# A four-part layer kernel: key weights of all router options loaded early and selected by one-hot factors, peer weighting moved between engines, fewer branches

## The edit

In the peer loop the threshold of the picked cells becomes a Relu with a scale and a bias on ScalarE (`mask`), and its product with the exponentials a GpSimd instruction (`chosen`); the order of work within a step changes on TensorE (`back` ahead of the next neighbour sum), ScalarE and GpSimd. The branches of the first seven `gin_end` calls become one (`gin_large`). The key weights of all three options are loaded before the router. Its small arithmetic is done on all 128 partitions, so that each partition holds the three one-hot factors, and the weights are multiplied and added into `wA`. The key and query products go in three stretches of 417, 417 and 416 columns, one 128-row block at a time, over four PSUM banks, in place of ten tiles of 125. The other weights of the option are still loaded after the selection.

```diff
-REPLACED = -3.0e38
-TAKEN = -1.0e38
+REPLACED = -1.5 * 2.0 ** 125
+MASK_SCALE = -(2.0 ** -125)
+THIRDS = [(0, 417), (417, 834), (834, NODES)]
+UNITS = len(THIRDS) * FC
...
-        psKQ = [cols(1), cols(3)]
+        KQ_BANKS = (1, 2, 3, 4)
+        def unit(u):
+            lo, hi = THIRDS[u // FC]
+            return ps[:, KQ_BANKS[u % FC], 0:hi - lo], u % FC, slice(lo, hi)
...
 # SyncE
             sp.dma_start(rw1, w_view(a["rw1"])).then_inc(router_in, 16)
+            sp.dma_start(wA[:, :, :], w_view(a["wk0"])).then_inc(wk_in, 16)
+            sp.wait_ge(f_simS, 2 * TILES + FREE)
+            for i in (1, 2):
+                sp.dma_start(wk_option[i], w_view(a[f"wk{i}"])).then_inc(wk_in, 16)
...
-                    repeated(wA, "wk", wk_in)
                     sp.wait_ge(n_dense, TILES)
                     sp.dma_start(wC[:, :, :], w_view(a[f"wq{i}"])).then_inc(wq_in, 16)
-                    repeated(wB, "wv", wv_in)
+                    sp.wait_ge(wk_set, FC)
+                    repeated(wB, "wv", [wv_in] * FC)
...
 # GpSimd
+            def chosen(t, k):
+                hs = slice(4 * k, 4 * k + 4)
+                g.wait_ge(p_mask, 2 * t + k + 1)
+                g.wait_ge(p_exp, 2 * t + k + 1 + FREE)
+                nc.gpsimd.tensor_tensor(left[0:ROWS, hs, :], left[0:ROWS, hs, :], grid[0:ROWS, hs, :], ALU.mult
+                                        ).then_inc(p_weight, 1)
 # order in a step, before: pair_scores x2, coefficients(t-3), gelu_end, shift, gelu_tile, residual2,
 #   gelu_half, lower_rows x2, norm_scale, inv_std, norm_low
 # after: pair_scores x2, gelu_end, shift, chosen 0, gelu_tile, chosen 1, residual2, lower_rows x2,
 #   gelu_half, norm_scale, inv_std, coefficients(t-2), norm_low
...
 # ScalarE
+            def mask(t, k):
+                hs = slice(4 * k, 4 * k + 4)
+                act.wait_ge(p_pick, picked(t, 3, k))
+                nc.scalar.activation(left[0:ROWS, hs, :], left[0:ROWS, hs, :], ACT.Relu, scale=MASK_SCALE,
+                                     bias=nhalf[0:ROWS, 0:1]).then_inc(p_mask, 1)
 # order in a step, before: exps 0, queries_S, rows_T, exps 1, sims 0, hidden, sims 1, up_S, tanh,
 #   chosen_exps, diagonals, norm_high, front, weights_S
 # after: queries_S, exps 0, rows_T, sims 0, exps 1, hidden, mask 0, sims 1, mask 1, chosen_exps, tanh,
 #   up_S, diagonals, norm_high, weights_S, front
...
+            act.wait_ge(wk_in, 16 * 3)
+            act.wait_ge(r_one, 1)
+            for f in range(FC):
+                nc.scalar.mul(wA[:, f, :], wA[:, f, :], rt[:, 29:30]).then_inc(wk_scaled, 1)
...
 # VectorE
-            def chosen(t, k):
-                hs = slice(4 * k, 4 * k + 4)
-                v.wait_ge(p_pick, picked(t, 3, k))
-                v.wait_ge(p_exp, 2 * t + k + 1 + FREE)
-                nc.vector.scalar_tensor_tensor(left[0:ROWS, hs, :], left[0:ROWS, hs, :], TAKEN, grid[0:ROWS, hs, :],
-                                               ALU.is_le, ALU.mult).then_inc(p_weight, 1)
 # inv_sums(t - 2) comes after the third top stage, not after the fourth
...
+            nc.vector.tensor_scalar(rt[:, 29:30], rt[:, 24:25], -1.0, 1.0, ALU.mult, ALU.add).then_inc(r_one, 1)
...
+            for f in range(FC):
+                for i in (1, 2):
+                    n_kv = KV_OPTS[i]
+                    if i == 1:
+                        v.wait_ge(wk_scaled, f + 1)
+                    else:
+                        v.wait_ge(wk_part, f + 1)
+                    reps = HEADS // n_kv
+                    w = wA[:, f, :].rearrange("p (k r d) -> p r k d", r=reps, d=DHEAD)
+                    o = wk_option[i][:, f, :].rearrange("p (k d) -> p k d", d=DHEAD)
+                    part, done = rt[:, 29 + i:30 + i], wk_part if i == 1 else wk_set
+                    # one instruction for option 2 (o broadcast), two for option 1:
+                    nc.vector.scalar_tensor_tensor(w[:, r, :, :], o, part, w[:, r, :, :], ALU.mult, ALU.add)
...
 # TensorE
+            def gin_large(tiles):
+                with pe.If(large == 1):
+                    pe.wait_ge(ln3_done, TILES + FREE)
+                    for t in tiles:
+                        ...
             def gin_end(t):
                 for f in range(FC):
-                    sum_term(t, f, TILES - 1, 0, adj_h)
-                with pe.If(large == 1):
-                    ...
-                for f in range(FC):
-                    last = sum_term(t, f, TILES - 1, 1, adj_h, stop=f == FC - 1)
+                    for i in range(2):
+                        last = sum_term(t, f, TILES - 1, i, adj_h, stop=f == FC - 1 and i == 1)
...
                     gin_part(6, range(9))
+                    gin_large(range(EARLY))
                 if there(t):
                     sage_dense(t)
+                if there(t - 2):
+                    back(t - 2)
                 if more:
                     sage_sum(t + 1)
                 ...
                 if there(t):
                     front_rows(t)
-                if there(t - 2):
-                    back(t - 2)
...
-            mm(psE[0:1, 4:7], hidr[:, :], rw2[:, :], start=True, stop=True).then_inc(r_logit, 1)
+            mm(psE[:, 4:7], hidr[:, 0:1].broadcast_to([128, 128]), rw2[:, :], start=True, stop=True).then_inc(r_logit, 1)
...
-            pe.wait_ge(wk_in, 16 * FC)
-            for t in range(TILES):
-                if t >= 2:
-                    pe.wait_ge(k_low, t - 1 + FREE)
-                to_cols(psKQ[t % 2], wA, tile_of_x4(t)).then_inc(k_k, 1)
+            def to_unit(u, w, f):
+                o, c, at = unit(u)
+                return mm(o, w[:, f, 128 * c:128 * c + 128], x4T[:, f, at], start=f == 0, stop=f == FC - 1)
+            for f in range(FC):
+                pe.wait_ge(wk_set, f + 1)
+                for u in range(FC):
+                    last = to_unit(u, wA, f)
+                    if f == FC - 1:
+                        last.then_inc(k_k, 1)
+            for u in range(FC, UNITS):
+                pe.wait_ge(k_low, u - FC + 1 + FREE)
+                for f in range(FC):
+                    last = to_unit(u, wA, f)
+                last.then_inc(k_k, 1)
 # queries: the same twelve units, with wC
```

More of the change, by code:

```diff
@@ L132, in build @@
         hidr = sb("hidr", [128, 1])
-        rt = sb("rt", [1, 32])
-        rb2 = sb("rb2", [1, 3])
+        rt = sb("rt", [128, 32])
+        rb2 = sb("rb2", [128, 3])
         seli = sb("seli", [1, 2], I32)
@@ L209, in build @@
         rw1 = wdT[:, :, 0:128]
+        wk_option = (wA[:, :, :], wB[:, :, 0:256], wB[:, :, 256:320])
         bias_c = diag[:, 0, 0:3 * FC].rearrange("p (i j) -> p i j", i=3)
@@ L316, in build @@
         p_shift = sem("p_shift")
+        p_mask = sem("p_mask")
         p_e16 = sem("p_e16")
@@ L355, in build @@
         wk_in = sem("wk_in")
+        r_one = sem("r_one")
+        wk_scaled = sem("wk_scaled")
+        wk_part = sem("wk_part")
+        wk_set = sem("wk_set")
         wq_in = sem("wq_in")
@@ L513, in repeated @@
                             sp.dma_start(dst, rows_.unsqueeze(2).broadcast_to([128, n_kv, reps, DHEAD])
-                                         ).then_inc(arrived, 16)
-                    repeated(wA, "wk", wk_in)
+                                         ).then_inc(arrived[f], 16)
                     sp.wait_ge(n_dense, TILES)
                     sp.dma_start(wC[:, :, :], w_view(a[f"wq{i}"])).then_inc(wq_in, 16)
-                    repeated(wB, "wv", wv_in)
+                    sp.wait_ge(wk_set, FC)
+                    repeated(wB, "wv", [wv_in] * FC)
                     sp.dma_start(wD[:, :, :], w_view(a[f"wo{i}"])).then_inc(wo_in, 16)
[L521 to L525, removed]
+            for n, (lo, hi) in enumerate(THIRDS):
+                at = slice(lo, hi)
+                sp.wait_ge(k_high, FC * (n + 1) + FREE)
+                sp.wait_ge(k_low, FC * (n + 1) + FREE)
                 for k in (key_h, key_l):
@@ L529, in _ @@
                     sp.dma_start(kk[0:64, 1, :, at], kk[64:128, 1, :, at]).then_inc(k_crossed, 16)
[L530 to L534, removed]
+            for n, (lo, hi) in enumerate(THIRDS):
+                at = slice(lo, hi)
+                sp.wait_ge(q_high, FC * (n + 1) + FREE)
+                sp.wait_ge(q_low, FC * (n + 1) + FREE)
                 qq = query.rearrange("p (c e) n -> p e c n", e=2)
@@ L714, in peer_step @@
                     lower_rows(t - 2, 1)
+                if there(t - 1):
+                    gelu_half(t - 1)
                 if there(t - 3):
@@ L718, in peer_step @@
                     inv_std(2 * t, x1_dve, 3 * t + 3, x1_rstd, 0)
+                if there(t - 2):
+                    coefficients(t - 2)
                 if there(t - 3):
@@ L899, in peer_step @@
             def peer_step(t):
+                if there(t - 1):
+                    queries_S(t - 1)
                 if there(t - 2):
                     exps(t - 2, 0)
-                if there(t - 1):
-                    queries_S(t - 1)
```

(115 more changed lines are left out.)

19 lines of the change are left out of this document (9 added, 10 removed).

## What the kernel has to compute

```python
x = x + sage(layernorm(x))        # two mean-aggregating graph layers
x = x + peer(layernorm(x))        # product-key experts, 8 heads, top 16
x = x + gin(layernorm(x))         # h + sum over neighbours, two dense layers
x = x + routed_attention(layernorm(x))

def peer(x):
    q = x @ w_q / sqrt(1 + eps)
    v0, i0 = top_k(sim[0], 16); v1, i1 = top_k(sim[1], 16)
    scores, pk = top_k(v0[..., :, None] + i0[..., None, :], 16)
    h = gelu(q . weights_down[pk]) * softmax(scores)
    return h . weights_up[pk]

def routed_attention(x):
    logits = relu(x.mean(axis=1) @ r_w1 + r_b1) @ r_w2 + r_b2
    sel = argmax(softmax(logits))     # one of three weight sets
    # option i: 8, 4 or 1 key/value heads, repeated to 8
    return gqa(x, wq[sel], wk[sel], wv[sel], wo[sel], n_kv[sel])
```

## Where the time went without the edit

| what | value |
|---|---|
| median of 3 runs | 1110.57 us (1108.5 to 1114.4) |
| profiled execution, own time | 1113.84 us |
| profiled execution, span | 1111.8 us |
| TensorE matmul busy | 1010.5 us (91%) |
| VectorE busy | 690.7 us (62%) |
| ScalarE busy | 437.1 us (39%) |
| GpSimd busy | 175.4 us (16%) |
| chain that ended last | TensorE 74%, VectorE 14%, ScalarE 5%, issue 4%, DMA 1% |

### Its profile

The page is one execution under the profiler, slowest core; times in us unless marked ns, Lnnn a source line. Parts: engine busy times, 40 slices in busy tenths (PEclk is TensorE's granted clock), DMA queues, the critical chain, the costliest instruction groups (busy, mean ns, idle before and its releaser), DMA issues.

```text
span 1111.8 us, 22526 instructions
## 1 busy us (share of the span) xinstructions
PE 1010.5 (91%) x7852; PEld 750.3 (67%) x7852; DVE 690.7 (62%) x1948; ACT 437.1 (39%) x1001; POOL 175.4 (16%) x322
## 2 busy tenths in 40 slices
PE   3999999979888889798799859999999999999997
PEld 1444556656666666588678559955877778777775
DVE  7899834199999999992032323313666567566653
ACT  4433521123444444454121213323554545545452
POOL 2000000023545555453010100000000000000000
PEclk9999999999999999899899969999999999999999
DMA  4600010000000000200000062310000000000000
GB/s 139 149 1 1 1 58 1 11 11 11 11 9 9 9 9 9 76 12 2 4 1 2 1 152 47 70 23 1 1 10 9 9 0 9 9 9 9 9 0 19
DMA packets 24208, 25.73 MB, mean 23 GB/s; under 512 B 11109, under 2 KB 15461, under 8 KB 24143
## 3 DMA queue, kind: packets, MB, share of 16 engines
q1 hardware_dynamic: 24142, 24.82, 8.5%
HBM read 18.41 MB, written 2.56 MB: 19 GB/s over the span
## 4 chain that ended last, share of the span: by engine, by line
PE 74%; DVE 14%; ACT 5%; issue 4%; DMA 1%; DVEq 1%; POOL 0%; SPq 0%; ACTq 0%; POOLq 0%
PE ps L1644 14%; PE ps L1637 14%; PE ps L1916 7%; PE ps L1901 6%; PE ps L1657 4%; PE ps L1876 4%; PE ps L1535 3%; PE ps L1546 3%; PE ps L1714 3%; PE ps L1500 3%; PE ps L1877 3%; DVE nmax L1433 3%; PE ps L1607 2%; ACT adj L996 2%; PE ps L1509 2%
## 5 line engine op out<-in xcount | busy, mean ns | idle before, releaser
L996 ACT ACTIVATE adj<-ps,nmax 125x226 f32<-125x226 f32 (+3 forms) x160 | 123.5, 776 | 143.8 <-DVE nmax L1433 74.8
L1433 DVE TENSOR_REDUCE nmax<-ps 125x1 f32<-125x1250 f32 x80 | 115.6, 1445 | 34.9 <-PE ps L1877 33.9
L1901 PEld LDWEIGHTS ps<-ident,adj 125*125 125x125 f32 x800 | 119.5, 189 | 17.4 <-issue 0.5
L1901 PE MATMUL ps<-ident,adj 125*125 125x125 f32 x800 | 128.9, 276 | 0.7 <-DVE regB L1449 0.3
L1637 PE MATMUL ps<-wD,colB 128*125 128x512 f32 x200 | 91.3, 599 | 6.1 <-ACT regB L1011 4.4
L1876 PE MATMUL ps<-adj,regA 128*125 128x512 f16 (+2 forms) x240 | 86.2, 360 | 2.7 <-ACT adj L996 2.6
L1877 PE MATMUL ps<-adj,regA 128*125 128x512 f16 (+2 forms) x240 | 81.7, 341 | 0.0
L734 POOL COPY adj<-rinv 125x512 f32<-125x512 f32 x10 | 6.1, 613 | 453.6 <-DVE rinv L1471 453.6
L1637 PEld LDWEIGHTS ps<-wD,colB 128*125 128x125 f32 x200 | 36.3, 189 | 49.3 <-issue 43.2
L1273 DVE FIND_INDEX8 i<-v,work 125x8 uint32<-125x256 f32 x160 | 63.9, 416 | 0.0
L1271 DVE MAX8 v<-work 125x8 f32<-125x256 f32 x160 | 55.9, 411 | 12.6 <-ACT work L852 12.6
(11 more groups left out here) (243 smaller groups left out, 2133.1 us busy)
## 6 DMA issues: line engine op xcount, KB each, us to landing
xres<-in_x SPq DMA_DIRECT2D x10, 250.0 KB
adj<-adj SPq DMA_DIRECT2D x8, 312.5 KB, 6.0
out_x<-adj SPq DMA_DIRECT2D x10, 250.0 KB
regA<-in_x SPq DMA_DIRECT2D x1, 2000.0 KB
regA<-adj SPq DMA_DIRECT2D x4, 312.5 KB, 4.1
wA<-in_Wl0T SPq DMA_DIRECT2D x1, 1024.0 KB, 13.5
wB<-in_Wr0T SPq DMA_DIRECT2D x1, 1024.0 KB, 6.1
wC<-in_Wl1T SPq DMA_DIRECT2D x1, 1024.0 KB, 22.0
```

The costliest lines, as they stand in the source:

```text
L996: nc.scalar.activation(probs[h % 2][:, lo:hi], psScore(h % 2)[:, lo:hi], ACT.Exp, bias=nmax[0:ROWS, h:h + 1], accum_out=psum_p[0:ROWS, i, ...
L1433: nc.vector.tensor_reduce(nmax[0:ROWS, h:h + 1], psScore(h % 2), X, ALU.max, negate=True).then_inc(a_max, 1)
L1901: last = tr(psTP[bank][:, ROWS * (k - lo):ROWS * (k - lo + 1)], probs[h % 2][:, ROWS * k:ROWS * (k + 1)], idr)
```

## On the chip

Change in run time: -2.9%.

The changed kernel took 1079.38 us (median of 4 runs, 1075.49 to 1081.54) beside 1111.32 us before. The ratio is 0.9708, with a 95% interval of 0.9669 to 0.9748. The profiled execution took 1081.54 us, with a span of 1079.7 us.

What follows compares the result with a forecast made beforehand. VectorE, busy 27.65 of a 28.70 us loop step, was taken as the tighter engine. Loop 15, branches 5, key start 6 and wider products 5 sum to 31 us: 1110.6 - 31 = about 1080 us, range 1068 to 1092.

Steps and rivals of the forecast that it cites:

- VectorE sets the loop's step: Peer loop: VectorE, busy 27.65 of 28.70 us, is the tighter engine; moving 1.71 us off it gives 27.0 us a step.
- The loop gives 15 us: Peer loop: ten shorter steps would give 17 us; first and last ones overlap differently, so 15 us was taken.
- TensorE's wait for the normalised rows (1.58 us): Peer loop: this wait before the transposes should be covered by weighting matmuls and neighbour sum placed ahead of them.
- The way to the other side: Peer loop: earlier weighting matmuls wait for mask, product, lower rows; 3 us more a step, kernel 1125 us; held unlikely.
- Branches, 5 us: Second graph stage: one branch replaces seven; a 2.90 us wait stood before one following sum; 5 us for all together.
- Keys start 6 us earlier: Router: with key weights on chip, key products start at about 649.6 us instead of 655.68, 6 us gained.
- Wider products, 2.4 us each for keys and queries, 5 together: Key and query products: 417 columns at an estimated 0.70 us; queries 33.5 against 35.9 us, the same gain for keys.
- only the first key tile stays slow: Key products: the slow first key tile stays, since TensorE still idles before it; no size given.

## Looking back

### Why the prediction was right, and where it was not

The prediction said 1080 us, between 1068 and 1092; the time was 1079.4 us. The main cause of the gain of 32 us is that a step of the loop that holds the second sage layer and the peer block became 1.6 us shorter, mainly because two instructions, the threshold of the picked cells and its product with the exponentials, left VectorE, the engine that set the step. The loop gives 15.4 us in all. The rest came from fewer branches (6.8 us), from key weights that were on chip before the selection was known, and from wider key and query products.

**VectorE sets the loop's step: right.** The prediction held that the step shortens by what leaves VectorE. The step was to be 28.70 - 1.71 = 27.0 us and is 27.08, with 1.04 us of idle time on VectorE, where it had 1.05 before. With only these two instructions moved, and the old order kept on TensorE, ScalarE and VectorE, the step was 27.4 us and the kernel 10.0 us faster than with the whole old loop (1084.8 against 1094.8 us). With only the new orders of work on the engines, and the two instructions still on VectorE, the step was 28.5 us and the gain 2.8 us, which is not told from nothing. The page GPSIMD Engine Reference of the Trainium skill, section Engine selection, says that GpSimd is about two times slower than VectorE at elementwise work with two inputs. The trace agrees: the product took 1.34 us on GpSimd, where VectorE had done threshold and product together in 1.01 and 0.70 us, so it is 1.3 to 1.9 times that. The move pays here since GpSimd was busy only 14.16 of the 28.70 us of a step.

**The loop gives 15 us: right in sum, not in its parts, and so in part luck.** With the old loop put back the kernel took 1094.8 us, so the loop is worth 15.4 us. The prediction put all of it on the two instructions. They gave 10.0 us where the old orders were kept and 12.6 us on top of the new ones (1092.0 against 1079.4 us). The other 5.3 us (7.1 by the ratios) came from the order on ScalarE together with VectorE's earlier sums, two moves that were not run apart: with the old order there, TensorE waited 1.33 us a step for the query columns, and 3.65 us once as the loop filled. The prediction did not price these moves.

**TensorE's wait for the normalised rows (1.58 us) would be covered by moving the weighting matmuls ahead of them: it was, and it was worth nothing.** With the weighting matmuls and GpSimd's coefficient product both back in their old places, TensorE waited 0.98 us in each step, and the kernel took 1079.4 us, as the changed one, with a step of 27.10 against 27.08 us. This wait of an engine that does not set the step was not time to be had.

**The way to the other side:** the prediction named as the strongest way to a slower kernel that the weighting matmuls, now earlier, wait 3 us more a step for mask, product and lower rows. They waited 0.63 us. A danger close to it was real, and lay the other way round: with the weighting matmuls late and GpSimd's coefficient product early, GpSimd waited 5.6 us in order, VectorE 3.7 us for GpSimd, the step was 30.4 us, and the kernel took 1111.5 us, the whole gain gone.

**Branches, 5 us: the right cause, a little small, and one part of it not seen.** With a branch for each tile again the kernel took 1086.2 us, 6.8 us more, with waits of 2.35, 1.64 and 2.81 us in TensorE's timeline in place of one of 2.90. The prediction counted waits alone. Before the change they were 2.30, 1.14, 2.90 and 0.65 us, after it 2.90, which is 4.1 us less. TensorE's own work between the end of the loop and the mean of all rows, which feeds the router, also took 2.9 us less, 111.51 in place of 114.38 us for the same 974 matmuls, at a granted clock of 0.97 in place of 0.95: behind the last long wait before the change the clock was 0.50 for 9.2 us. Such a fall is not in every trace: in the run that had the old loop and the new branches the same work took 109.4 us at 1.00. The queue that brings instructions moved 0.75 MB before, 0.66 MB after, and 0.70 MB with these branches back. The page Runtime: NRT & Kernel Launch of the Trainium skill, section Instruction fetch mechanics, says that a taken branch to code outside what has been fetched ahead stalls until a DMA has brought it. The fewer bytes on that queue agree with this, but no run here sees the fetch itself, and why these waits are there is not shown.

**Keys start 6 us earlier, from weights that are on chip before the selection: right, with 5.4 us.** The start was 12.93 us after the mean of all rows before and 7.57 us after. The router's small arithmetic, now on 128 partitions, took 5.10 us from the mean to the selection in place of 4.49, which the prediction did not count. The work from the selection to the first product, for which it gave 2.3 us without a row, took 2.47. With the load put behind the selection again the start was 13.63 us after the mean, and the kernel took 1086.6 us, 7.2 us more; up to the values the traces show 4.8 us of it.

**Wider products, 2.4 us each for keys and queries, 5 together: the step that failed, in its size.** The prediction took 0.70 us for a product of 417 columns, an estimate for which it gave no row. The queries' 48 products took 33.74 us, 0.703 us each, so the estimate held. The queries went from 35.73 to 33.58 us, 2.1 us, near the forecast. The keys went from 37.84 to 37.03 us, 0.8 us only. The forecast held that only the first key tile stays slow, and took its loss to be the same. The first 16 of the new products took 14.30 us at a granted clock of 0.80. At 1.00 they took 11.47 us, as a run with three filler matmuls, whose result is never read, in the wait ahead of them shows. The loss is 2.8 us, against 37.84 - 35.73 = 2.1 us before. In seven other traces the same 16 took 13.8 to 14.1 us, a loss of 2.3 to 2.6. Ahead of them TensorE was busy 2.42 of 7.57 us, at a granted clock of 0.50, which is 1.2 GHz. The page TensorE: Matmul & The Clock Gate of the Trainium skill, section Part 1: The HAM clock gate, says that TensorE runs at 1.2 GHz when it has been idle and at 2.4 GHz when busy; the trace agrees, with 0.50 in that wait and 1.00 behind the filler. So 0.7 us of the shortfall of 1.6 us is the clock in the profiled execution, and 0.2 to 0.5 in the others. Another 0.6 us is what the keys still took beyond the queries behind the filler (34.19 against 33.58 us), 0.24 of it a wait for VectorE after the first 16; the rest was not taken apart, and the old ten tiles of 125 columns were not run by themselves.

That the sum came out so close is luck: the misses were opposite. Keys and queries gained 3 us in place of 5, and the start of the keys 5.4 in place of 6, against 6.8 us (6.7 by the trace) for the branches in place of 5, and the orders of work made up in the loop what the two instructions lacked.

### What to carry to other kernels

Where two engines are both about 90% busy or more in a software-pipelined step, find the one whose idle time stays the same from variant to variant. Here it was VectorE, with 1.04 or 1.05 us in five kernels. With the new orders, 1.43 us of work taken from it made the step 1.43 us shorter (28.51 to 27.08); with the old orders, 1.45 us made it 1.31 us shorter. Waits of the other engine were worth little in the step. When an instruction moves to another engine, look at what it then stands in front of: a product placed one step early in GpSimd's order is free or costs the whole gain, depending on when its input is made. A value that decides between small weights can be applied as a factor on chip, so that the load need not wait for it.

### What the runs showed of the hardware that was not expected

- Branches over code that was not executed went with waits of TensorE of 1.1 to 2.9 us that nothing but its own issue explains in the profile: three with a branch for each tile (2.30, 1.14 and 2.90 us before the change, 2.35, 1.64 and 2.81 us with the branches put back), and one of 2.90 us with one branch for seven tiles. Behind the 2.90 us before the change the granted clock was 0.50 for 9.2 us.
- Three matmuls with no use, 4.2 us in a wait of 4.7 us, raised the granted clock of the 16 products behind them from 0.80 to 1.00 (14.30 to 11.47 us). By the medians (1078.2 against 1079.4 us) this is not told from nothing.
- The fused threshold and product took VectorE 1.01 us where a GpSimd instruction ran in part of that time, and 0.70 us where none did, in the same step of the kernel before. That the one causes the other was not tested.
